# GpSimd's expert program written out per chunk with indices read in place, and value weights applied once in the projecting stage

**Profile.** How to read it: one execution, slowest core, us unless ns; L and a number is a source line. 1 busy time by engine, 2 the same in 40 slices (tenths; PEclk the granted TensorE clock), 3 DMA queues, 4 the chain that set the end, 5 groups by cost and what they waited for, 6 DMA issues and landing times. The chain is left out here.

```text
span 2520.2 us, 41989 instructions
## 1 busy us (share of the span) xinstructions
PE 1929.1 (77%) x10126; PEld 1523.9 (60%) x10126; DVE 1652.2 (66%) x3657; ACT 1074.1 (43%) x2338; POOL 1467.6 (58%) x1311
## 2 busy tenths in 40 slices
PE   1899977877777896899368866776676648998897
PEld 0677643433444686799357644444444538998897
DVE  8999755555555324688666666666666567777675
ACT  5788500000000233465433355555555315555554
POOL 0456377777777200555511377777777127888886
PEclk9999987787777795899779988888989569999998
DMA  4000233333333202576300133333334526666665
GB/s 146 1 1 1 67 102 105 105 104 104 105 105 105 32 0 107 177 252 228 102 12 21 35 108 108 107 107 108 108 108 105 122 107 209 201 205 202 203 201 141
DMA packets 106548, 281.41 MB, mean 112 GB/s; under 512 B 24436, under 2 KB 61048, under 8 KB 93336
## 3 DMA queue, kind: packets, MB, share of 16 engines
q0 software_dynamic: 58832, 135.84, 20.9%
q1 hardware_dynamic: 36656, 133.37, 15.2%
q10 hardware_dynamic: 11032, 11.90, 1.3%
HBM read 250.04 MB, written 30.98 MB: 112 GB/s over the span
## 5 line engine op out<-in xcount | busy, mean ns | idle before, releaser
L881 PE MATMUL p_part<-edge_rows,one_hot 128*128 128x256 f32 x1664 | 618.4, 489 | 295.8 <-DVE one_hot L731 131.4
L881 PEld LDWEIGHTS p_part<-edge_rows,one_hot 128*128 128x128 f32 x1664 | 325.9, 228 | 551.8 <-DVE one_hot L731 218.2
L652 POOL DMA_INDIRECT edge_rows<-xn_d,gather_idx x416 | 394.9, 949 | 149.4 <-issue 122.2
L652 POOL DMA_INDIRECT edge_rows<-xj_d,gather_idx x416 | 395.5, 951 | 134.2 <-issue 117.7
L780 DVE TENSOR_TENSOR node_sums<-node_sums,p_part 128x256 f32 x416 | 175.0, 421 | 203.1 <-PE p_part L881 201.5
L660 ACT ACTIVATE gather_idx<-sorted_edges 128x4 int32 (+1 forms) x214 | 42.7, 201 | 506.3 <-PE p_part L881 482.7
L1363 POOL TENSOR_TENSOR w_lo_e<-w_raw_early,w_hi_e 128x2048 fp32r<-128x2048 f32 x48 | 221.0, 4607 | 62.3 <-DVE w_lo_e L1430 61.6
L672 ACT ACTIVATE att<-a_rows,edge_rows 128x128 f32 x416 | 161.1, 399 | 210.8 <-DMA edge_rows<-xj_d,gather_idx 209.7
L731 DVE SCALAR_TENSOR_TENSOR one_hot<-iota_row,sorted_edges,att 128x128 f32<-128x128 f32 x416 | 144.6, 348 | 146.9 <-ACT att L672 136.3
L1464 PE MATMUL p_Y_e<-w_hi_e,h_hi_e 128*128 128x256 f32 x768 | 228.7, 298 | 2.1 <-DVE h_lo_e L1445 2.1
L1339 ACT ACTIVATE p_H_e<-p_H_e,bias_e 128x256 f32<-128x256 f32 x384 | 156.2, 445 | 155.9 <-PE p_H_e L1466 155.9
(11 more groups left out here) (356 smaller groups left out, 4253.9 us busy)
## 6 DMA issues: line engine op xcount, KB each, us to landing
w_raw_early<-in_f_w SPq DMA_DIRECT2D x78, 1024.0 KB, 5.0
w_raw_e<-in_f_w SPq DMA_DIRECT2D x24, 1024.0 KB, 4.8
edge_rows<-xn_d,gather_idx POOLq DMA_INDIRECT x416, 2.7
edge_rows<-xj_d,gather_idx POOLq DMA_INDIRECT x416, 2.8
bias_e<-in_f_b SPq DMA_DIRECT2D x50, 132.0 KB, 2.2
xn_d<-x_normed SPq DMA_DIRECT2D x10, 640.0 KB, 3.2
y_d<-out_rows_e ACTq DMA_DIRECT2D x16, 256.0 KB, 3.1
out<-x_res SPq DMA_DIRECT2D x1, 3328.0 KB, 11.5
```

The costliest lines, as they stand in the source:

```text
L652: g.indirect_dma_start(out=rows[:, s, :], out_offset=None, in_=table, in_offset=bass.IndirectOffsetOnAxis(ap=idx[:, s // QT, s % QT:s % QT ...
L881: nc.tensor.matmul(part[s % 4][0:P, 0:D], hot[:, s, :], rows[:, s, 0:D], start=True, stop=True).then_inc(summed, 1)
```

**Timings so far.**

| what | value |
|---|---|
| median of 3 executions | 2518.79 us (2516.78 to 2519.92) |
| profiled execution, its own time | 2522.1 us |
| its span in the trace | 2520.2 us |
| busy over the span | PE 77%, DVE 66%, POOL 58%, ACT 43% |
| stretch 2100 to 2520 us (30 of the second layer's 32 chunks) | PE 368.18 us, POOL 337.57, DVE 288.98, ACT 237.09 busy; granted clock 0.94 |
| stretch 1000 to 1200 us (first layer's experts) | PE 183.62 us, DVE 149.50, POOL 109.79, ACT 104.66 busy; granted clock 0.92 |
| stretch 1200 to 1500 us (combining, then the projecting stage) | PE 197.41 us, DVE 189.99, ACT 118.87, POOL 108.39 busy; granted clock 0.85 |

**Reference program.**

```python
# second layer's attention, per head: k = elu(xn Wk) + 1, v = xn Wv, q = elu(xn Wq) + 1
k_sum = k.sum(axis=2)
D_inv = 1.0 / jnp.maximum(jnp.einsum('bhnd,bhd->bhn', q, k_sum), 1e-06)
context = jnp.einsum('bhnd,bhne->bhde', k, v)
attn = jnp.einsum('bhnd,bhde->bhne', q, context) * D_inv[..., None]
...
# second layer's experts (top 2 of 8; the first layer's are top 1 with a capacity, and relu)
for e in range(E):
    h = jax.nn.gelu(xf @ W1[e] + b1[e], approximate=False)
    out = out + w_dense[:, e:e + 1] * (h @ W2[e] + b2[e])
```

**Patch.** In the expert stages, GpSimd's loop is written out for every chunk. The two index copies per chunk, the waits on them and their tiles are gone; the indirect DMAs take a column of `slot_node` itself. The wait for the earlier scatter now stands ahead of the wait for the scaled rows. The low part of the very first weight is made by VectorE at the stage's start, ahead of its first split, and no longer by GpSimd.

In the projecting stage, the values are no longer computed per tile. The stage sums (rows of xn)-transposed times key features over all tiles, and multiplies that sum by the value weights once at the end, which is the same sum in another order. `p_v`, its matmuls and ScalarE's copies are gone; the key sums get two matmuls of one column per tile (`pS`); the normalized rows `xs` are now read by the sums as well, so a row tile waits for the sums of five tiles before; after the last tile come two copies, four matmuls (over a 256 by 256 product) and the copies to `ctx` in two parts.

```diff
...
-                def pick(n, h):
-
-                    g.tensor_copy(pick_idx[:, h, :], k.slot_node[:, bass.ds(n * nt, nt)]).then_inc(pick_staged, 1)
-                    g.wait_ge(pick_staged, n + 1)
-                    g.sem_inc(begun, 1)
+                def pick(n):
+
                     for t in range(nt):
                         g.indirect_dma_start(
-                            out=rows[h][:, t, :], out_offset=None, in_=k.xn_d,
-                            in_offset=bass.IndirectOffsetOnAxis(ap=pick_idx[:, h, t:t + 1], axis=0)).then_inc(rows_in[h], 16)
-
-                def add(r, h, begin):
-
-                    n = r * 2 + h
+                            out=rows[n % 2][:, t, :], out_offset=None, in_=k.xn_d,
+                            in_offset=bass.IndirectOffsetOnAxis(ap=k.slot_node[:, n * nt + t:n * nt + t + 1], axis=0))\
+                            .then_inc(rows_in[n % 2], 16)
+
+                def add(n):
+
+                    h = n % 2
+                    if n:
+                        g.wait_ge(y_out[1 - h], (n + 1) // 2 * 16 * nt)
+                        g.sem_inc(y_free[1 - h], 1)
                     g.wait_ge(scaled, (n + 1) * nt)
-                    g.tensor_copy(add_idx[:, h, :], k.slot_node[:, bass.ds(n * nt, nt)]).then_inc(add_staged, 1)
-                    if h or not begin:
-                        g.wait_ge(y_out[1 - h], (r + h) * 16 * nt)
-                        g.sem_inc(y_free[1 - h], 1)
-                    g.wait_ge(add_staged, n + 1)
-                    g.sem_inc(begun, 1)
                     for t in range(nt):
                         g.indirect_dma_start(
-                            out=out, out_offset=bass.IndirectOffsetOnAxis(ap=add_idx[:, h, t:t + 1], axis=0),
+                            out=out, out_offset=bass.IndirectOffsetOnAxis(ap=k.slot_node[:, n * nt + t:n * nt + t + 1], axis=0),
                             in_=y[h][:, t, :], in_offset=None, compute_op=ALU.add).then_inc(y_out[h], 16)
 
-                pick(0, 0)
-                pick(1, 1)
-                low(0, 1)
+                pick(0)
+                pick(1)
+                g.wait_ge(first_low, 1)
+                g.sem_inc(w_lo[0], 1)
                 low(1, 2)
-
-                def two_chunks(r, begin):
-                    for h in range(2):
-                        n = r * 2 + h
+                for n in range(chunks):
+                    if n + 2 <= chunks:
                         g.wait_ge(turned, 1 + n + 1)
-                        pick(n + 2, h)
+                        pick(n + 2)
+                    if n + 2 < chunks:
                         g.wait_ge(w_lo[1], 1 + n + 2)
-                        low(h, n + 3)
-                        if layer:
-                            add(r, h, begin)
-
-                two_chunks(0, True)
-                with g.Fori(1, chunks // 2 - 1) as r:
-                    two_chunks(r, False)
-                g.wait_ge(turned, 1 + chunks - 1)
-                pick(chunks, 0)
+                        low(n % 2, n + 3)
+                    if layer:
+                        add(n)
                 if layer:
-                    for h in range(2):
-                        add(chunks // 2 - 1, h, False)
                     g.wait_ge(y_out[1], chunks // 2 * 16 * nt)
 
             @block.vector
...
+                v.wait_ge(w_hi[0], 1)
+                v.tensor_tensor(lo[0][0][:, :], raw[0][0], hi[0][0][:, :].bitcast(F32), ALU.subtract).then_inc(first_low, 1)
...
-        low, kk, vv = sb("k_low", [P, D]), sb("k_feat", [P, GT, D]), sb("v_rows", [P, GT, D + 1])
+        low, kk = sb("k_low", [P, D]), sb("k_feat", [P, GT, D])
         xi = sb("xi_T", [128, GT, KD, P])
         ba, warm = sb("ba12", [128, 1]), sb("warm", [128, 1])
...
-                            s.activation(vv[:, :, D], k.valid[:, bass.ds(r * GT, GT)], ACT.Copy).then_inc(v_ready, 1)
-                        s.activation(vv[:, t, 0:D], pV[0:P, 0:D], ACT.Copy).then_inc(v_ready, 1)
...
+                    v.wait_ge(ctx_mm, 1 + r * GT + t + 1)
...
-                v.wait_ge(ctx_mm, 1 + T + 1)
+                v.wait_ge(ctx_mm, 1 + GT + T + 1)
+                for i in range(KD):
+                    v.tensor_copy(kx[:, i, :], pc[i][:, 0:D]).then_inc(ctx_out, 1)
+                for h in range(HEADS):
+                    i, q = h * HD // 128, h * HD % 128
+                    v.tensor_copy(k.ctx[q:q + HD, i, 1, q:q + HD], pS[q:q + HD, i:i + 1].broadcast_to([HD, HD]))
+                v.wait_ge(ctx_mm, 1 + GT + T + 2)
                 for h in range(HEADS):
                     i, q = h * HD // 128, h * HD % 128
                     v.tensor_copy(k.ctx[q:q + HD, i, 0, q:q + HD], pc[i][q:q + HD, h * HD:(h + 1) * HD])
-                    v.tensor_copy(k.ctx[q:q + HD, i, 1, q:q + HD], pc[i][q:q + HD, D:D + 1].broadcast_to([HD, HD]))
 
...
+                slots_free(pe, GT, ctx_mm)
...
-                    pe.wait_ge(v_ready, 1 + m + 1 + r + 1)
                     for i in range(KD):
-                        last = nc.tensor.matmul(pc[i][:, 0:D + 1], kk[:, t, i * 128:(i + 1) * 128], vv[:, t, :],
-                                                start=False, stop=False)
+                        nc.tensor.matmul(pc[i][:, 0:D], xs[:, t, i * 128:(i + 1) * 128], kk[:, t, :],
+                                         start=False, stop=False)
+                    for i in range(KD):
+                        last = nc.tensor.matmul(pS[:, i:i + 1], kk[:, t, i * 128:(i + 1) * 128],
+                                                k.valid[:, bass.ds(m, 1)], start=False, stop=False)
                     last.then_inc(ctx_mm, 1)
...
-                        pe.wait_ge(v_ready, 1 + m + r + (t > 0))
-                        for bank, at in ((pK, 0), (pV, D)):
-                            for i in range(KD):
-                                last = nc.tensor.matmul(bank[0:P, 0:D], xT[:, t, i, :], w["m1_WkvT"][:, i, at:at + D],
-                                                        start=i == 0, stop=i == KD - 1)
+                        for i in range(KD):
+                            last = nc.tensor.matmul(pK[0:P, 0:D], xT[:, t, i, :], w["m1_WkvT"][:, i, 0:D],
+                                                    start=i == 0, stop=i == KD - 1)
...
-                    last = nc.tensor.matmul(pc[i][:, 0:D + 1], k.ones[0:1, :], zero[:, :], start=False, stop=True)
+                    nc.tensor.matmul(pc[i][:, 0:D], k.ones[0:1, :], zero[:, :], start=False, stop=True)
+                nc.tensor.matmul(pS[:, 0:KD], k.ones[0:1, :], zero[:, 0:KD], start=False, stop=True).then_inc(ctx_mm, 1)
+                pe.wait_ge(ctx_out, KD)
+                for i in range(KD):
+                    for j in range(KD):
+                        last = nc.tensor.matmul(pc[i][:, 0:D], kx[:, j, i * 128:(i + 1) * 128],
+                                                w["m1_WkvT"][:, j, D:2 * D], start=j == 0, stop=j == KD - 1)
                 last.then_inc(ctx_mm, 1)
```

More of the change, by code:

```diff
@@ L1276, in experts @@
         warm = sb("warm", [128, 1])
-        pick_idx, add_idx = sb("pick_idx", [128, 2, nt], I32), sb("add_idx", [128, 2, nt], I32)
         pT, pH, pY = ps("p_T"), [ps(f"p_H{i}") for i in range(pairs)], [ps(f"p_Y{i}") for i in range(nt)]
@@ L1281, in experts @@
         rows_in, bias_in, y_out = ([sem(f"{s}{h}") for h in range(2)] for s in ("rows_in", "bias_in", "y_out"))
-        pick_staged, add_staged, scaled = sem("pick_staged"), sem("add_staged"), sem("scaled")
-        y_free, begun = [sem(f"y_free{h}") for h in range(2)], sem("dma_begun")
+        scaled, first_low, y_free = sem("scaled"), sem("first_low"), [sem(f"y_free{h}") for h in range(2)]
         turned, x_high, x_split = sem("turned"), sem("x_high"), sem("x_split")
@@ L1609, in project @@
         xj, z, junk = sb("xj", [P, GT, XJW]), sb("xj_z", [P, D]), sb("xj_wa2", [P, D])
-        low, kk, vv = sb("k_low", [P, D]), sb("k_feat", [P, GT, D]), sb("v_rows", [P, GT, D + 1])
+        low, kk = sb("k_low", [P, D]), sb("k_feat", [P, GT, D])
         xi = sb("xi_T", [128, GT, KD, P])
         ba, warm = sb("ba12", [128, 1]), sb("warm", [128, 1])
-        zero = sb("zero_row", [1, D + 1])
-        pT, pJ, pK, pV, pI, pA = (ps(n) for n in ("p_pT", "p_xj", "p_k", "p_v", "p_xi", "p_a1"))
+        zero, kx = sb("zero_row", [1, D]), sb("xk_sums", [128, KD, D])
+        pT, pJ, pK, pI, pA, pS = (ps(n) for n in ("p_pT", "p_xj", "p_k", "p_xi", "p_a1", "p_ksum"))
         pc = [ps(f"p_ctx{i}") for i in range(KD)]
@@ L1619, in project @@
         xj_max, xi_max, xj_free, z_ready = sem("xj_max"), sem("xi_max"), sem("xj_free"), sem("z_ready")
-        a2_ready, v_ready, low_ready, exp_ready = sem("a2_ready"), sem("v_ready"), sem("low_ready"), sem("exp_ready")
+        a2_ready, low_ready, exp_ready, ctx_out = sem("a2_ready"), sem("low_ready"), sem("exp_ready"), sem("ctx_out")
```

(10 more changed lines are left out.)

**Estimate beforehand.** The prediction took GpSimd to pace the second layer's expert stage, and TensorE after the change. Gains of 35 (that stage), 8 (expert stages' starts) and 11 us (projecting stage) sum to 54, from 2518.8 to about 2465 us, range 2438 to 2492.

**After the run.** Run time went down by 3.0%.

The changed kernel takes 2442.12 us (median of four, 2439.05 to 2448.76) where the kernel before takes 2517.82 us beside it: a ratio of 0.9702, 95% interval 0.9681 to 0.9723, about 76 us less. The traces divide the difference as follows; an expert stage is counted from the writing of `slot_node`, and the two spans differ by 79.6 us.

A forecast was written before the change was run, and what follows sets the result against it.

The forecast's parts named there:

- 8 us taken for the starts of the expert stages: Start of each expert stage: a low part and two copies with waits leave GpSimd's way to the first product, 4 us each.
- This step, that GpSimd paces and that TensorE would pace afterwards: Second layer's expert stage: GpSimd sets the pace; relieved of about 2.8 us a chunk, rows arrive in time and TensorE paces.
- The step that was mis-sized: Second layer's expert stage: gain is TensorE's 1.35 us wait a chunk, 43 us over 32 chunks, taken as 35.
- a new limit that might show up: Second layer's expert stage: a scatter, a transfer or VectorE may end some chunk later, so 35 us instead of 43.
- The 2.8 us a chunk counted as GpSimd's relief: Second layer's expert stage: pick copy 0.92 us, its wait 0.87, add copy 0.19, its wait 0.84, all taken from GpSimd.
- The first layer's loop: First layer's expert loop, without scatters: nothing more taken as gain.
- The projecting stage, 11 us in the sum: Projecting stage: dropping value matmuls shortens VectorE's wait, 0.6 us over 25 tiles, 15 us, less about 4 for the end product.
- The other side: Expert stage: straight code's fetching or in-place index costs GpSimd over 2.8 plus 0.5 us a chunk; about 2530 us; slower 0.03.
- the other 19 us of gain: Outside the second layer's expert loop: 8 us for the expert stages' starts and 11 us for the projecting stage.

**Why the prediction was right in direction and short in size.**

The time forecast was 2465 us, in a range of 2438 to 2492; it is 2442.12. The forecast was 54 us faster and the kernel is 76 us faster. By the traces the second layer's expert stage gave 28 us more than was taken for it and the projecting stage 1 to 2 more, while 8 us taken for the starts of the expert stages did not come. That the 8 us cover part of the 28, and that the time stays 4 us inside the range, is luck.

- **Main cause.** In the second layer's expert stage GpSimd, with the gathers and scatters of rows on its queue, set the pace at 13.64 us a chunk, and the change took the index copies and the waits on them from it, so that TensorE sets the pace at 11.65 us. With both copies put back into the changed kernel, its program still written out, it took 2499.99 us against 2442.12: they carry about 58 of the 76 us. With GpSimd relieved in another way, its low part halved in the kernel before and the copies left in, the time fell to 2459.46 us: occupation of GpSimd it was. This step, that GpSimd paces and that TensorE would pace afterwards, was right.
- **The step that was mis-sized.** I valued the relief at TensorE's waits for gathered rows alone, 1.35 us over 32 chunks, 43 us, and shaved it to 35 for a new limit that might show up. Over 30 chunks the waits were indeed 40.5 us and went to 0.0, but TensorE's busy time fell as well, from 368.75 to 349.50 us. Its 12.3 us a chunk outside the waits were not its floor: after a wait of 2.86 us the granted clock stood at 0.50 (1.2 GHz) for 3.4 us, so that this chunk worked for 13.00 us and an undisturbed one for 11.55. Waits gone, the clock is 1.00 throughout and a chunk takes 11.65. The Trainium skill, page "TensorE: Matmul & The Clock Gate", Part 1, says that the array runs at one of two levels and drops to the lower when it idles; the trace agrees, with 0.50 after the wait and 0.99 to 1.00 behind it, though not every wait of that length is followed by the lower level. The whole stage gave 63 us in the traces where 35 stood in the sum (the times put the expert part at 62); no new limit showed up, for TensorE is busy in 349.50 of 349.50 us. The 2.8 us a chunk counted as GpSimd's relief are too many, since some 0.6 us of the pick copy's record overlap the scatter before it; this did not enter the sum.
- **The starts of the expert stages, 8 us in the sum, gave nothing.** I took 4 us a stage for getting GpSimd's first low part and two index copies out of the way of the first product. The low part did come last, but only 0.8 us (first layer) and 0.6 us (second) behind the first rows, which have to be gathered, landed, turned and split; moving it could win no more than that. From the writing of `slot_node` (the slots' node numbers), which opens the stage, to the first product it took 12.23 us in both layers before, and 13.81 and 11.34 after. With that low part put back on GpSimd in the changed kernel it took 11.12 us in the first layer, but the stage took 204.8 us against 205.8 and the kernel 2441.36, the same. On VectorE it held up a gather, 3.00 us instead of 0.96; on GpSimd it held up VectorE's low part of the second weight, 6.83 us instead of 2.28.
- **The first layer's loop, nothing in the sum, gave nothing:** 206.4 and 205.8 us. There GpSimd has no scatters and waited for VectorE before and after (55.8 and 70.8 us ahead of its low parts); from the fourth turning on TensorE ran at 11.5 to 11.9 us a chunk in both.
- **The projecting stage, 11 us in the sum, gave 12.7.** With this part alone the kernel took 2504.09 us against 2516.74. VectorE's wait for the signal behind key and value matmuls fell from 27.1 to 8.0 us over the 25 tiles, TensorE's key sums took back 12.6 us of the 26.3 of the value matmuls, and VectorE's last sum of a projected tile (`xj_z`) comes 8.9 us before the end of the stage in the old kernel and 11.4 in the new, so by this measure the product at the end cost about 2.5 us where 4 were taken.
- **The other side, that straight code or the index in place would cost GpSimd more than it saves, did not come.** A gather with its index in place took 0.95 to 1.01 us where nothing held it, against 0.95 to 1.01 before. The written-out program as such is not to be told from the loop: with the copies in it, it took 2499.99 us (0.9908 to 0.9957 of the kernel before), the loop beside the same projecting stage 2504.09 (0.9933 to 0.9965). The price of 2530 us that I gave this way does not add up either: 16 us on 2518.8 are about 2535, and about 2516 with the other 19 us of gain kept.

What stays open: how near GpSimd is to setting the pace again. In the 30 chunks of the changed kernel it is busy for 315.92 of 349.50 us, and the rest is nearly all gaps of 0.17 and 0.30 us between its instructions. What a faster TensorE would be worth there, no run shows.

**What to carry to other kernels.**

When an engine off the array paces a stage, do not value its relief by the array's waits alone: look at the granted clock behind these waits, and take the array's floor from chunks that ran at the full clock (here 11.6 us, not the mean of 12.3). A small copy that stages an index is dear on the pacing engine by the wait on it as well as by itself (here 0.84 us of wait on a copy of 0.19); where an operand can be read in place, take it from there. And before moving work away from a stage's start, see which input of the first product comes last, and by how much (here 0.8 and 0.6 us).

**What the runs showed of the hardware that I had not expected.**

A gather that GpSimd issues while VectorE subtracts one SBUF tile from another is held until VectorE is done. In the changed kernel's loop, in order of time:

```profile
2101.22 2.28 DVE L1415 TENSOR_TENSOR w_lo_e<-w_raw_early,w_hi_e 128x2048 fp32r<-128x2048 f32 x1
```

```profile
2101.54 2.85 POOL L1367 DMA_INDIRECT rows_e<-xn_d,slot_node  x1 [0.30 <-issue]
2104.69 0.99 POOL L1367 DMA_INDIRECT rows_e<-xn_d,slot_node  x1 [0.30 <-issue]
```

VectorE ends at 2103.50 and the gather at 2104.39 us, 0.89 us later, about what it takes alone (0.99 the next one). At the start of the first layer's stage it is the same: VectorE ends at 1020.72 and the gather of 3.00 us at 1021.56, 0.84 later. The Trainium skill, page "SBUF — State Buffer", section "Who interferes with whom", says that a VectorE instruction with two SBUF inputs contends with a GpSimd instruction that reads SBUF; the trace agrees for an indirect DMA, which reads its indices there, with 2.85 and 3.00 us against 0.96 to 0.99. Which access of the gather is held, no run shows. One that started first was not held: at 2089.69 us, 0.04 us ahead of VectorE's instruction, a gather took 1.01 us.

The hold falls on other instructions too. In the kernel before it falls on the second scatter of a chunk: one issued 0.44 us behind the start of VectorE's subtraction took 3.29 us, the one ahead of it 1.62. And it goes the other way: with the first low part put back on GpSimd, and its two first low parts running until 1029.04 us, VectorE's subtraction that started at 1024.37 took 6.83 us and ended 2.16 us behind them, about what it takes alone (2.28).

So the change moved the hold more than it removed it: the mean scatter fell from 2100 to 1597 ns and the mean gather rose from 998 to 1393. The longer gathers cost nothing here, since TensorE paces.
